# Typed transform of the table stage of a graph transformer: from eight matmuls on 128 rows to four groups of four on 32 rows

**Profile.** One profiled execution on the slowest core, in us unless ns is written; L12 is line 12 of the kernel. 1 busy time (PEld: TensorE's weight loads), 2 busy tenths in 40 slices (PEclk: granted clock), 3 DMA queues, 4 the chain that ended last, 5 costly groups with the idle time before them and its releaser, 6 DMA issues. The chain is left out here.

```text
span 4957.6 us, 127351 instructions
## 1 busy us (share of the span) xinstructions
PE 4010.1 (81%) x27570; PEld 3555.9 (72%) x27570; DVE 3522.8 (71%) x12411; ACT 3203.9 (65%) x7488; POOL 3174.5 (64%) x3460
## 2 busy tenths in 40 slices
PE   4978888888788788888899787888888888788876
PEld 3767777777777777777667677777777777777765
DVE  2327777777777777778733577777777777777777
ACT  2337777777777777777323577777777777777761
POOL 1037777777777777777100777777777777777750
PEclk7988999999999998999899889999989999999988
DMA  5456666666666666666134666666666666666641
GB/s 163 185 199 186 195 192 192 192 190 190 191 191 190 192 193 189 192 194 192 24 152 185 202 186 194 195 193 193 194 193 191 192 191 191 193 192 192 194 126 52
DMA packets 743148, 896.36 MB, mean 181 GB/s; under 512 B 125402, under 2 KB 597070, under 8 KB 742222
## 3 DMA queue, kind: packets, MB, share of 16 engines
q0 software_dynamic: 155136, 423.83, 30.5%
q1 hardware_dynamic: 585422, 464.57, 30.2%
q10 hardware_dynamic: 1792, 0.10, 0.0%
HBM read 795.86 MB, written 92.18 MB: 179 GB/s over the span
## 5 line engine op out<-in xcount | busy, mean ns | idle before, releaser
L631 POOL DMA_INDIRECT edge_kv<-kv_table,edge_ix x3232 | 3111.0, 963 | 963.8 <-issue 902.4
L753 PE MATMUL bank<-edge_onehot,edge_msg 128*128 128x128 f32 x6464 | 985.0, 308 | 104.9 <-DVE edge_msg L829 104.0
L838 DVE TENSOR_TENSOR acc<-acc,bank 128x128 f32 x3232 | 920.5, 285 | 187.1 <-PE bank L758 52.5
L651 ACT ACTIVATE edge_dist<-ramp,edge_ix 128x128 bf16<-128x128 f32 x3232 | 1021.8, 390 | 0.0
L753 PEld LDWEIGHTS bank<-edge_onehot,edge_msg 128*128 128x128 f32 x6464 | 885.9, 216 | 133.7 <-issue 93.2
L724 PE MATMUL bank<-edge_spread,edge_qw 128*128 128x128 f32 x6464 | 932.3, 290 | 32.0 <-DMA edge_qw<-queries 21.0
L740 PE MATMUL bank<-edge_prod,head_sum 128*128 128x128 f32 x6464 | 914.9, 293 | 0.3
L724 PEld LDWEIGHTS bank<-edge_spread,edge_qw 128*128 128x128 f32 x6464 | 843.3, 204 | 52.0 <-ACT edge_spread L665 23.1
L740 PEld LDWEIGHTS bank<-edge_prod,head_sum 128*128 128x128 f32 x6464 | 819.9, 202 | 18.3 <-DVE edge_prod L822 0.7
L732 PE MATMUL bank<-ident,edge_kv 128*128 128x128 f32 x3232 | 528.5, 289 | 276.2 <-DMA edge_kv<-kv_table,edge_ix 274.6
L829 DVE TENSOR_TENSOR edge_msg<-edge_kv,edge_wts_e 128x512 f32<-128x512 f32 x808 | 506.8, 689 | 233.2 <-ACT edge_wts_e L703 232.9
(11 more groups left out here) (136 smaller groups left out, 3762.5 us busy)
## 6 DMA issues: line engine op xcount, KB each, us to landing
edge_qw<-queries SPq DMA_DIRECT2D x3232, 64.0 KB
edge_pl<-places SPq DMA_DIRECT2D x202, 512.0 KB
kv_table<-tab_rows SPq DMA_DIRECT2D x100, 768.0 KB, 3.3
edge_kv<-kv_table,edge_ix POOLq DMA_INDIRECT x3232
edge_em<-edge_masks SPq DMA_DIRECT2D x202, 192.5 KB
queries<-tab_q_rows SPq DMA_DIRECT2D x50, 128.0 KB, 1.8
edge_tm<-tile_masks SPq DMA_DIRECT2D x202, 4.0 KB
ntype_i<-in_node_type SPq DMA_DIRECT2D x1, 3125.0 KB, 11.6
```

Of the source, the lines that this page charges most:

```text
L631: pool.indirect_dma_start(kv[ch.tri][:, j, :], None, table[:, :], bass.IndirectOffsetOnAxis(ap=ix[ch.tri][:, j:j + 1], axis=0)).then_inc(s ...
L651: last = a.activation(dist[q % 2][:, k, :], ramp[:, :], ACT.Abs, bias=rel[:, j:j + 1], scale=-1.0)
L753: last = t_.matmul(ag_ps[q % 2][:, k * TE:(k + 1) * TE], msg[:, q * QT + k, :], onehot[ch.par][:, q * QT + k, :], start=True, stop=True)
L838: v.tensor_tensor(acc[:, bass.ds(at[j], TE)], acc[:, bass.ds(at[j], TE)], ag_ps[q % 2][:, k * TE:(k + 1) * TE], ALU.add).then_inc(s["added ...
```

**Starting point.**

| what | value |
|---|---|
| time, median of 3 | 4958.95 us (4952.76 to 4963.79) |
| span of the profiled execution | 4957.6 us |
| granted TensorE clock over the span | 0.906 |
| busy: PE, DVE, ACT, POOL | 81%, 71%, 65%, 64% |
| table stage, blocks | 50 |
| TensorE busy in 100 to 150 us (table stage of layer 1) | 50.00 us |
| VectorE, ScalarE busy there | 17.73 us, 15.71 us |

**Reference program.**

```python
def typed_linear(x, tids, W):
    out = jnp.zeros((x.shape[0], W.shape[-1]), x.dtype)
    for t in range(W.shape[0]):
        out = out + jnp.where((tids == t)[:, None], x @ W[t], 0.0)
    return out

k = typed_linear(x, ntype, Wk).reshape(n, H, HD)
q = typed_linear(x, ntype, Wq).reshape(n, H, HD)
v = typed_linear(x, ntype, Wv).reshape(n, H, HD)
k_e, q_e, v_e = (k[src], q[dst], v[src])
for t in range(ET):
    m = (etype == t)[:, None, None]
    kw = kw + jnp.where(m, jnp.einsum('ehd,hdo->eho', k_e, Watt[:, t]), 0.0)
    mv = mv + jnp.where(m, jnp.einsum('ehd,hdo->eho', v_e, Wmsg[:, t]), 0.0)
a = jnp.sum(kw * q_e, axis=-1) * pri.T[etype] / SQRT_D
# then: softmax of a over the edges of each dst, sum of mv * attn by dst,
# typed_linear with Wa, and the gate with x
```

**Modification.** The 128 rows of the transform's contraction are cut into four groups of 32 (two heads each). For group g one matmul takes 32 partitions of the keys (or values), all 128 nodes of the half, and the 32 columns of `bd` of these two heads for all six edge types: 192 columns. Keys and values of group g go to the two halves of one bank, `tab_ps[g]`. ScalarE evacuates banks 0 and 2, VectorE banks 1 and 3, each copy putting keys and values into `rows` in runs of 32 floats. The queries of a half are multiplied just ahead of the transform of that half; there are two mask buffers, filled two blocks ahead; the store of queries follows the store of the first half; and the loops over blocks are unrolled on TensorE, VectorE and ScalarE.

```diff
@@ -362,7 +362,6 @@
 
 def tables(nc, l, s, banks, x_t, acc, ntype_b, Wk, Wq, Wv, pri, Watt, Wmsg, table, queries):
 
-    HALF = ET // 2 * D
     with ExitStack() as ctx:
         def sb(name, shape, dt=F32):
             return ctx.enter_context(nc.sbuf_tensor(f"tab_{name}_{l}", shape, dt))
@@ -370,15 +369,25 @@
         wk, wq, wv = sb("wk", [P, NT, D]), sb("wq", [P, NT, D]), sb("wv", [P, NT, D])
         bd = sb("bd", [P, 2, ET, D])
         prior = sb("prior", [P, ET])
-        masked = sb("masked", [P, NT, NB])
+        masked = [sb(f"masked{i}", [P, NT, NB]) for i in range(2)]
         kv_t = sb("kv_t", [P, 2, NB])
         q_rows = sb("q_rows", [P, 2, D])
         rows = sb("rows", [P, 2, ET, 2, D])
         kv_ps, q_ps, tab_ps = banks[0], banks[1], banks[2:6]
         loads = 3 + 1 + 2 * H
+        RG = 4
+        HP = P // RG
 
         def blocks(b):
             return l * NBLK + b
+
+        def typed(g, i):
+
+            return rows[:, i, :, :, g * HP:(g + 1) * HP].rearrange("p t k f -> p k t f")
+
+        def made(g):
+
+            return tab_ps[g][:, 0:2 * ET * HP].rearrange("p (k t f) -> p k t f", k=2, t=ET)
 
         def load_transform(eng, i, a):
             eng.wait_ge(s["bd_zero"], l + 1)
@@ -396,13 +405,13 @@
                 load_transform(sp, 0, Watt)
                 with sp.Fori(0, NBLK) as b:
                     for i in range(2):
-                        if i == 0:
-                            sp.wait_ge(s["q_sb"], (blocks(b) + 1))
-                            sp.dma_start(queries[bass.ds(b * NB, NB), :].rearrange("(i p) f -> p i f", p=P), q_rows[:, :, :]).then_inc(s["query_out"], 16)
                         sp.wait_ge(s["evac_act"], blocks(b) * 4 + 2 * (i + 1))
                         sp.wait_ge(s["evac_dve"], blocks(b) * 4 + 2 * (i + 1))
                         sp.dma_start(table[bass.ds(b * (NB * ET) + i * (P * ET), P * ET), :].rearrange("(p t) f -> p (t f)", t=ET),
                                      rows[:, i, :, :, :].rearrange("p t k f -> p (t k f)")).then_inc(s["table_out"][i], 16)
+                        if i == 0:
+                            sp.wait_ge(s["q_sb"], (blocks(b) + 1))
+                            sp.dma_start(queries[bass.ds(b * NB, NB), :].rearrange("(i p) f -> p i f", p=P), q_rows[:, :, :]).then_inc(s["query_out"], 16)
                 sp.wait_ge(s["query_out"], (l + 1) * NBLK * 16)
                 for i in range(2):
                     sp.wait_ge(s["table_out"][i], (l + 1) * NBLK * 16)
@@ -417,35 +426,30 @@
                 v = nc.vector
 
                 def mask(b):
+                    if b >= 2:
+                        dve.wait_ge(s["kvq_done"], blocks(b) - 1)
                     for t in range(NT):
-                        v.scalar_tensor_tensor(masked[:, t, :], ntype_b[:, bass.ds(b * NB, NB)], float(t), x_t[:, bass.ds(b * NB, NB)],
+                        v.scalar_tensor_tensor(masked[b % 2][:, t, :], ntype_b[:, b * NB:(b + 1) * NB], float(t), x_t[:, b * NB:(b + 1) * NB],
                                                ALU.is_equal, ALU.mult).then_inc(s["masked"], 1)
 
-                def evac(b):
-                    for i in range(2):
-                        for hf in range(2):
-                            dve.wait_ge(s["tables_mm"], blocks(b) * 8 + (i * 4 + 2 + hf + 1))
-                            if hf == 0:
-                                yield i
-                            v.tensor_copy(rows[:, i, 3 * hf:3 * hf + 3, 1, :], tab_ps[2 + hf][:, 0:HALF].rearrange("p (t f) -> p t f", f=D)).then_inc(s["evac_dve"], 1)
+                def evac(b, i):
+
+                    for g in range(1, RG, 2):
+                        dve.wait_ge(s["tables_mm"], blocks(b) * 8 + (i * RG + g + 1))
+                        if g == 1 and blocks(b) > 0:
+                            dve.wait_ge(s["table_out"][i], blocks(b) * 16)
+                        v.tensor_copy(typed(g, i), made(g)).then_inc(s["evac_dve"], 1)
 
                 mask(0)
                 dve.wait_ge(s["w_in"], 16 * loads * (l + 1))
                 v.scalar_tensor_tensor(bd[:, 0, :, :], bd[:, 0, :, :], 1.0 / float(HD) ** 0.5, prior[:, :].unsqueeze(2).to_broadcast([P, ET, D]),
                                        ALU.mult, ALU.mult).then_inc(s["bd_scaled"], 1)
-
-                def block_of(b, more, reuse):
-                    if more:
-                        dve.wait_ge(s["kvq_done"], (blocks(b) + 1))
-                        mask(b + 1)
-                    for i in evac(b):
-                        if reuse:
-                            dve.wait_ge(s["table_out"][i], (blocks(b) * 16))
-
-                block_of(0, True, l > 0)
-                with dve.Fori(1, NBLK - 1) as b:
-                    block_of(b, True, True)
-                block_of(NBLK - 1, False, True)
+                mask(1)
+                for b in range(NBLK):
+                    evac(b, 0)
+                    evac(b, 1)
+                    if b + 2 < NBLK:
+                        mask(b + 2)
 
             @block.tensor
             def _(pe):
@@ -453,58 +457,69 @@
                 pe.wait_ge(s["w_in"], 16 * loads * (l + 1))
                 pe.wait_ge(s["bd_scaled"], l + 1)
 
-                def block_of(b, reuse):
+                def project(b):
+
                     pe.wait_ge(s["masked"], (blocks(b) + 1) * NT)
-                    if reuse:
-                        pe.wait_ge(s["q_sb"], blocks(b))
+                    if blocks(b) > 0:
                         pe.wait_ge(s["kv_sb"], blocks(b))
                     for i, w in enumerate((wk, wv)):
                         for t in range(NT):
-                            last = t_.matmul(kv_ps[:, i * NB:(i + 1) * NB], w[:, t, :], masked[:, t, :], start=(t == 0), stop=(t == NT - 1))
+                            last = t_.matmul(kv_ps[:, i * NB:(i + 1) * NB], w[:, t, :], masked[b % 2][:, t, :], start=(t == 0), stop=(t == NT - 1))
                     last.then_inc(s["tables_kv"], 1)
-                    for i in range(2):
-                        for t in range(NT):
-                            last = t_.matmul(q_ps[:, i * D:(i + 1) * D], masked[:, t, i * P:(i + 1) * P], wq[:, t, :], start=(t == 0), stop=(t == NT - 1))
-                    last.then_inc(s["kvq_done"], 1)
-                    pe.wait_ge(s["kv_sb"], (blocks(b) + 1))
-                    for i in range(2):
-                        for kv in range(2):
-                            for hf in range(2):
-                                if i == 1:
-                                    pe.wait_ge(s["evac_dve" if kv else "evac_act"], blocks(b) * 4 + (hf + 1))
-                                elif reuse:
-                                    pe.wait_ge(s["evac_dve" if kv else "evac_act"], blocks(b) * 4 - 2 + (hf + 1))
-                                t_.matmul(tab_ps[2 * kv + hf][:, 0:HALF], kv_t[:, kv, i * P:(i + 1) * P],
-                                          bd[:, kv, 3 * hf:3 * hf + 3, :].rearrange("p t f -> p (t f)"), start=True, stop=True).then_inc(s["tables_mm"], 1)
-
-                block_of(0, l > 0)
-                with pe.Fori(1, NBLK) as b:
-                    block_of(b, True)
+
+                def query(b, i):
+
+                    if i == 0 and blocks(b) > 0:
+                        pe.wait_ge(s["q_sb"], blocks(b))
+                    for t in range(NT):
+                        last = t_.matmul(q_ps[:, i * D:(i + 1) * D], masked[b % 2][:, t, i * P:(i + 1) * P], wq[:, t, :], start=(t == 0), stop=(t == NT - 1))
+                    if i == 1:
+                        last.then_inc(s["kvq_done"], 1)
+
+                def transform(b, i):
+
+                    if i == 0:
+                        pe.wait_ge(s["kv_sb"], blocks(b) + 1)
+                    for kv in range(2):
+                        for g in range(RG):
+                            r = slice(g * HP, (g + 1) * HP)
+                            if kv == 0:
+                                done = blocks(b) * 4 + (g // 2 + 1) - 2 * (1 - i)
+                                wait(pe, s["evac_dve" if g % 2 else "evac_act"], done)
+                            made_one = t_.matmul(tab_ps[g][:, kv * ET * HP:(kv + 1) * ET * HP], kv_t[r, kv, i * P:(i + 1) * P], bd[r, kv, :, r],
+                                                 start=True, stop=True)
+                            if kv == 1:
+                                made_one.then_inc(s["tables_mm"], 1)
+
+                for b in range(NBLK):
+                    project(b)
+                    query(b, 0)
+                    transform(b, 0)
+                    query(b, 1)
+                    transform(b, 1)
 
             @block.scalar
             def _(act):
                 a = nc.scalar
                 load_transform(act, 1, Wmsg)
 
-                def block_of(b, reuse):
-                    act.wait_ge(s["tables_kv"], (blocks(b) + 1))
-                    if reuse:
-                        act.wait_ge(s["tables_mm"], blocks(b) * 8)
```

(28 more changed lines are left out.)

**Forecast.** TensorE was taken to bound the table stage: the block period falls from 9.09 us to about 6.95 us, and 2.1 us x 50 = 105 us gives 4852 us, range 4800 to 4910.

**Effect.** New time over old: 0.9736, so faster.

| kernel | time, median | ratio to before |
|---|---|---|
| before, measured beside it | 4961.37 us (4952.76 to 4964.02) | 1 |
| after the change | 4831.30 us (4819.96 to 4832.38) | 0.9736 (0.9722 to 0.9750) |

The kernel is faster by 2.6%, 130 us. All of it lies in the two table stages. The first gather of the edge stage starts at 252.0 us where it started at 316.8; in the second layer the time from the last copy into `x_t` to the issue of the last table store falls from 239.2 to 174.8 us (2489.7 to 2728.9 before, 2418.9 to 2593.7 after). That is 64.8 + 64.4 = 129.2 us.

A forecast was written before the change was run, and what follows sets the result against it.

The forecast's parts named there:

- TensorE bounds the table stage, and a block less is time less: Table stage: TensorE is the bound, holding a block every 9.09 us; 50 blocks in two layers, 455 us.
- The same columns cost the same one after another, so the gain can only be overlap: Transform: sixteen matmuls of 192 columns replace eight of 384; one after another, 32 half records take 5.3 us.
- The second record of a float32 matmul waits for the first, so only a pair overlaps and the transform takes 2.7 us: Transform: a second record runs only beside the next matmul's first, so half the time, about 2.7 us, gaining 2.5 us.
- About 0.4 us a block comes back, 0.3 for the copy of keys and values and 0.1 for masks and banks: Around the transform: about 0.3 us waiting for the copy of keys and values, 0.1 us more for mask and bank waits.
- the numbers of the forecast: Wait before the transform: it follows projections by 0.65 us; the copy starts 0.28 us behind them and takes 0.60.
- the terms of the forecast: Block period: 3.92 us of projections and queries, about 2.7 us of transform, waits of 0.3 and 0.1; about 6.95 us.
- The side case, all four side by side: Transform: all four matmuls overlap, taking about 1.3 us; with evacuation waits the period is 6.0 us and the kernel 4805 us.
- The clock was taken as unchanged: Table stage: TensorE has the full clock, 1.00, and no slower clock was allowed for after the change.
- the 4980 us forecast for it: Transform: row groups do not overlap at all, it stays at 5.3 us, and a new wait of 0.3 us is added.

**Why the prediction was right, and which step of it missed.**

The prediction was 4852 us with a range of 4800 to 4910; measured were 4831.3 us, ratio 0.9736 (0.9722 to 0.9750). The main cause is that the four 32-row matmuls of a group run side by side in TensorE, which is the bound of the table stage: with the transform alone put back on whole rows the kernel took 4978.7 us, 147 us more (151 us by the ratios). That all four row groups overlap fully, whatever the order of the program, was not forecast, nor was the full price of the changes of rows; the two misses work against each other, and that the number came within 21 us is in part luck.

- **TensorE bounds the table stage, and a block less is time less: right.** The block's period went from 9.09 to 6.45 us, 132 us over 50 blocks, against 130 us between the medians. TensorE was busy 50.00 of 50 us before and 49.85 after, and no other engine took over as the bound: VectorE stands at 0.47, ScalarE at 0.42, DMA at 0.68 of the time.
- **The same columns cost the same one after another, so the gain can only be overlap: right.** With all groups made to read the same 32 rows (what belongs to rows 32 to 127 was left out), a half of the transform took 2.57 us of weight loads instead of 0.64, at the full clock.
- **The second record of a float32 matmul waits for the first, so only a pair overlaps and the transform takes 2.7 us: wrong.** It takes 1.60 us (0.64 + 0.96). Four records start within 0.08 us. Program order was the premise of this step, and it does not limit the overlap: with keys and values of a group issued one behind the other, so that four records in a row want the same rows, the first half still took 0.66 us and the kernel 4832.6 us. The trace does not say how the records come to start ahead of earlier ones on other rows. The Trainium skill, in "TensorE: Matmul & The Clock Gate", Part 3: Packing small matmuls, states that matmuls start strictly in program order. By a strict order of whole float32 matmuls the regrouped kernel would have needed 1.6 us a half; the trace does not agree, with 0.66. The same section states that four matmuls on 32 rows gained 3.07 times. Here the runs show four times for what is fed at the full clock, 2.57 us on one row group to 0.64 us on four; with the waits inside the groups it is 4.82 us of weight loads a block before to 1.60 us, 3.0 times.
- **About 0.4 us a block comes back, 0.3 for the copy of keys and values and 0.1 for masks and banks: too little.** Against a transform of 2 x 0.64 us, about 1.2 us came back. The term left out is the change between 128-row and 32-row matmuls, four times a block. The weight loads are idle 0.23 us at each of the two returns to 128 rows, 0.12 us at the second entry to 32 rows and 0.21 us at the first, 0.8 us in all. The wait for keys and values coincides with the first entry: it is 0.21 us with whole rows too, near the 0.23 us that the numbers of the forecast give (0.28 + 0.60 - 0.65). One more pair of changes, put in with a 32-row matmul, cost 0.46 us a block by the medians (23 us over 50 blocks against the same matmul on 128 rows) and 0.39 us by the traces, so two pairs explain 0.8 to 0.9 us. The Trainium skill, "TensorEngine Tiling (Array Packing)", Key Properties, says that a change of the tiling mode drains the engine; the 0.23 us gaps agree. The other 0.3 us is the second half of the transform, 0.96 us against 0.64; the likely reason is that it waits for the copies out of its banks, the last of which ends at 205.73 us while it is fed from 205.44 to 206.40. That wait is named by the trace only where the queries of both halves were multiplied ahead of the transform (4866.1 us): there the second half waited 0.85 us for a copy.
- **The two misses partly cancel.** The transform with the waits inside it was 1.1 us a block better than the 2.7 us forecast (1.60), what stands around it 0.5 to 0.6 us worse (0.9 against 0.4); the period came to 6.45 us against 6.95 (the terms of the forecast, 3.92 + 2.7 + 0.4 us, add up to 7.0). The side case, all four side by side with a period of 6.0 us and 4805 us, had the right mechanism and missed by 0.45 us a block: it allowed for evacuation waits, but had no term for the changes of rows either.
- **The clock was taken as unchanged: right, though it hung on the overlap.** It stayed at 1.00 in the table stage with the overlap. With the same matmuls on one row group it fell to 0.70 to 0.74 in the table stage, and the kernel took 5195.1 us. So a kernel whose row groups do not overlap would probably not have ended at the 4980 us forecast for it; the run used one row group for all, and four groups without overlap were not measured.
- **The rest of the change brings nothing by itself.** With whole rows in the new order, with the new masks and loops, the kernel was 22 us slower than before (ratio 1.0025 to 1.0054). Beside the overlapping groups the split of the queries is worth keeping: with both halves of the queries ahead of the transform the kernel lost 27 us by the ratios, since the second half then waits for the copies.

It wasn't tried whether two row groups that write one bank would still overlap, nor were the unrolled loops and the second mask buffer taken apart.

**What to carry to other kernels.**

Where a contraction is block-diagonal or short and TensorE is the bound, matmuls on different groups of 32 rows, each with its own bank, run four at a time even in float32, and their order among the groups did not matter here. Count a change from whole rows to row groups and back at 0.4 to 0.5 us, and put independent work between two uses of the same banks. Compare the feed (the span of the weight loads) and not the busy time of the matmuls: by the matmuls' records TensorE is busy 50.00 of 50 us before and 49.85 after.

**What the runs showed of the hardware that was not expected.**

- Matmuls on four row groups overlapped fully whether the program went around the groups or finished one before the next: 0.64 and 0.66 us for the sixteen records of a first half.
- Each way between 128-row and 32-row matmuls left the weight loads idle with no engine to wait for: 0.23 us on the return behind a half of the transform, 0.12 us behind a single 32-row matmul; 0.33 us on the entry behind a projection, 0.12 us behind query matmuls. A pair cost 0.39 us a block by the traces and 0.46 us by the medians.
- The granted clock fell to 0.50, the 1.2 GHz level, after 32-row matmuls had run one at a time, though TensorE's rows show next to no idle time (49.94 of 50 us busy in a window with a mean clock of 0.74). With four at a time it stayed at 1.00, the 2.4 GHz level, in windows with 49.85 of 50 us busy.
